# A two-layer decoder on one core: one expert's pieces in another order, the last routing steps moved forward, the first contexts loaded in the stage before

**Profiler page.** The page is one execution under the profiler, slowest core; times in us unless marked ns, Lnnn a source line. Parts: engine busy times, 40 slices in busy tenths (PEclk is TensorE's granted clock), DMA queues, the critical chain, the costliest instruction groups (busy, mean ns, idle before and its releaser), DMA issues. The chain is left out here.

```text
span 1845.9 us, 36898 instructions
## 1 busy us (share of the span) xinstructions
PE 1648.0 (89%) x12703; PEld 1361.0 (74%) x12703; DVE 1114.3 (60%) x2665; ACT 888.3 (48%) x2544; POOL 576.5 (31%) x896
## 2 busy tenths in 40 slices
PE   5997599999998786799999759999999879999988
PEld 3665467777776475688888647777777679999986
DVE  4776467777776443477776535666666434444446
ACT  2333256555555142255555534444444346666644
POOL 2112222433443243322221021323222256444413
PEclk8998699999998898799999879999999989999999
DMA  8000323443350353100000030000000032123001
GB/s 250 0 0 1 117 76 118 128 126 126 126 168 11 131 176 107 28 11 14 14 11 1 1 110 17 18 16 12 18 18 1 1 136 70 69 82 124 1 1 40
DMA packets 87274, 114.25 MB, mean 62 GB/s; under 512 B 4788, under 2 KB 76680, under 8 KB 86888
## 3 DMA queue, kind: packets, MB, share of 16 engines
q1 hardware_dynamic: 82008, 99.56, 16.9%
q0 software_dynamic: 5136, 12.98, 2.1%
HBM read 64.68 MB, written 47.84 MB: 61 GB/s over the span
## 5 line engine op out<-in xcount | busy, mean ns | idle before, releaser
L1027 ACT ACTIVATE c_probs<-ps,c_negmax 112x375 f32<-112x375 f32 x256 | 143.7, 581 | 2.1 <-DVE c_negmax L1126 2.1
L1224 PEld LDWEIGHTS ps<-const,c_probs 112*125 112x125 f32 x768 | 97.8, 193 | 48.1 <-DVE c_pT L1142 27.5
L1126 DVE TENSOR_REDUCE c_negmax<-ps 112x2 f32<-112x750 f32 x128 | 114.2, 934 | 25.6 <-PE ps L1255 25.6
L1224 PE MATMUL ps<-const,c_probs 112*125 112x112 f32 x768 | 115.9, 288 | 3.6 <-ACT c_probs L1027 2.4
L1924 PE MATMUL ps<-xnT,s_qkv 128*128 128x224 f32 x512 | 112.3, 369 | 4.6 <-ACT e_gate_up L1717 4.1
L1733 ACT ACTIVATE s_probs<-ps,s_negmax 112x112 f32<-112x112 f32 x256 | 86.7, 365 | 37.1 <-DVE s_negmax L1791 37.1
L1924 PEld LDWEIGHTS ps<-xnT,s_qkv 128*128 128x128 f32 x512 | 96.1, 196 | 10.7 <-ACT e_gate_up L1717 5.7
L1312 PE MATMUL ps<-parts 128*125 128x256 f32 (+1 forms) x480 | 91.0, 327 | 5.5 <-DVE X L1077 2.4
L2846 DVE TENSOR_TENSOR e_hid_low<-xnT,e_hid_high 128x528 fp32r<-128x528 f32 x56 | 41.5, 742 | 84.6 <-ACT e_hid_high L2763 84.6
L1015 ACT COPY c_pT<-ps 125x672 f32<-125x672 f32 x64 | 46.1, 720 | 84.7 <-PE ps L1224 84.7
L2536 PE MATMUL ps<-const,c_probs 112*125 112x112 f32 x384 | 66.1, 282 | 18.3 <-DVE c_pT L2360 13.0
(11 more groups left out here) (468 smaller groups left out, 5109.9 us busy)
## 6 DMA issues: line engine op xcount, KB each, us to landing
expert_rows<-d_zero SPq DMA_DIRECT2D x16, 2240.0 KB, 11.5
c_ctx_in<-in_ctx SPq DMA_DIRECT2D x32, 375.0 KB
e_x_in<-expert_rows SPq DMA_DIRECT2D x43, 128.0 KB, 2.1
expert_rows<-e_y POOLq DMA_DIRECT2D x43, 128.0 KB, 2.1
e_w_gate_even<-in_L_ffn_w_gate SPq DMA_DIRECT2D x4, 1024.0 KB, 5.0
e_w_fc_even<-in_L_ffn_w_c_fc SPq DMA_DIRECT2D x4, 1024.0 KB, 7.4
e_w_proj_even<-in_L_ffn_w_c_proj SPq DMA_DIRECT2D x4, 1024.0 KB, 10.4
c_kv<-in_L_ffn_w_gate SPq DMA_DIRECT2D x4, 1024.0 KB, 5.1
```

The source lines that it names most:

```text
L1027: last = nc.scalar.activation(probs[:, g % 2, r, :], ps[:T, r, 0:S], ACT.Exp, bias=negmax[:, par, h:h + 1], accum_out=sums[:, par, h:h + 1])
L1126: nc.vector.tensor_reduce(negmax[:, par, h:h + 3:2], ps[:T, 2 * piece:2 * piece + 2, 0:S], AX.X, ALU.max, negate=True).then_inc(max_done, 1)
L1224: last = nc.tensor.transpose(ps[:KC, BANK_PT + r % 2, k * T:(k + 1) * T], probs[:, g % 2, r, k * KC:(k + 1) * KC], ident[:T, :T])
```

**Timings so far.**

| | before |
|---|---|
| median of 3 runs, us | 1842.51 |
| lowest and highest, us | 1840.54, 1845.58 |
| profiled execution, own time, us | 1847.91 |
| its span, us | 1845.9 |
| TensorE matmul busy in the span | 1648.0 us (89%) |
| VectorE, ScalarE, GpSimd busy | 1114.3 (60%), 888.3 (48%), 576.5 (31%) us |
| mean granted TensorE clock | 0.948 of full speed |
| DMA, mean | 62 GB/s |

**Task.**

```python
x = x + L0_attn(layernorm(x))
x = x + L0_xattn(layernorm(x), ctx_1024)
x = x + L0_ffn(layernorm(x))
x = x + L1_attn(layernorm(x))
x = x + L1_xattn(layernorm(x), ctx_1024)
x = x + L1_ffn(layernorm(x))

# L0_ffn: a router over 16 experts of hidden width 128, top 2, and one shared expert for every row
router_logits = sigmoid(x @ gate_w + gate_b)
expert_values, expert_indices = top_k(router_logits, k=2)
expert_values = expert_values / sum(expert_values)
out = x + mlp(x, shared_wg, shared_wu, shared_wd) + weighted sum of the two experts

# L1_xattn: both sides are normalised, 8 heads of 64
cn = layernorm(context)
kv = cn @ Wkv
k, v = split(kv, 2)

# L1_ffn: 8 experts of hidden width 1024, top 2, each with 26 slots for each sequence
h = einp2 @ w_c_fc + b_c_fc
g = einp2 @ w_gate + b_gate
o = silu(h * g) @ w_c_proj + b_c_proj
```

**Change tried.** Three places change, none of them in what is computed.

1. Layer zero's last routing. The shared expert's products, in pieces, stand between other steps of the cross attention's tail. The gate products of sequence B - 2 come with the first step of the tail, those of B - 1 at its end, and the scatter of B - 2 is in the tail as well; `experts_0` begins with the ranks of B - 1.
2. Layer one's first contexts. A class `ContextEntry` holds their buffers and is made before self attention; the first two contexts are loaded and the first is normalised there. Of the key and value weights, ScalarE and GpSimd split the key half, VectorE the value half, and TensorE waits for the split at the first key product instead of at the start.
3. Layer one's first expert. GpSimd splits piece 7 ahead of the one-hot of the last sequence, the last ranks are taken a step sooner, and ScalarE rounds the second expert's pieces in the middle of a step.

The diff, cut to its core:

```diff
@@ SharedExpert
-    def up(self, pe, k, n):
+    def up(self, pe, k, n, parts=(0, 1)):
...
-        for c in range(2):
-            last = nc.tensor.matmul(self.bank(k, n), self.w.gate_up[:, E0, c, n * I0:(n + 1) * I0], x[:, c, :], start=(c == 0), stop=(c == 1))
-        last.then_inc(self.up_mm, 1)
+        for c in parts:
+            nc.tensor.matmul(self.bank(k, n), self.w.gate_up[:, E0, c, n * I0:(n + 1) * I0], x[:, c, :],
+                             start=(c == 0), stop=(c == 1)).then_inc(self.up_mm, 1)
@@ context_attention_0, gpsimd
             dispatch.scatter(pool, B - 4, 0)
+            dispatch.total(pool, B - 3, 1)
+            dispatch.scatter(pool, B - 3, 1)
             norm_power(nc, sh, pool, ln, B)
-            dispatch.total(pool, B - 3, 1)
             dispatch.keep_own(pool, B - 1, 1, side_done, steps.before(B - 1) + len(steps.now(B - 1)) + 3)
+            dispatch.total(pool, B - 2, 0)
             dispatch.keep_rows(pool, B - 2, 0)
             dispatch.add_rows(pool, B - 1, 1, xn_ready)
-            dispatch.scatter(pool, B - 3, 1)
-            dispatch.total(pool, B - 2, 0)
+            dispatch.scatter(pool, B - 2, 0)
@@ context_attention_0, scalar
-            copy_second(B * UNITS - 1)
+            copy_second(B * UNITS - 1, 0)
+            dispatch.exps(act, B - 2)
             shared.silu(act, 0)
             shared.silu(act, 1)
-            dispatch.exps(act, B - 2)
+            dispatch.exps(act, B - 1)
@@ context_attention_0, vector: the last unit of the last sequence, and the tail
+                closing = isinstance(b, int) and b == B - 1 and g == UNITS - 1
+                if closing:
+                    dispatch.place_rows(dve, B - 4, 0)
+                    dispatch.choose(dve, B - 3, 1, ("sigmoid", "best", "hot"))
...
+                if closing:
+                    inverse_sums(B, 1)
...
-            inverse_sums(B, 1)
-            evacuate("inverse", end, B, None)
-            dispatch.place_rows(dve, B - 4, 0)
+            evacuate("inverse_gate", end, B, None)
             scale_heads(B, end + 1)
-            shared.multiply(dve, 0)
-            dispatch.choose(dve, B - 3, 1, ("sigmoid", "best"))
+            dispatch.place_rows(dve, B - 3, 1)
+            dispatch.choose(dve, B - 2, 0, ("sigmoid", "best"))
             evacuate("result", end + 1, B, None)
             statistics(B, end + 2)
-            dispatch.choose(dve, B - 3, 1, ("hot",))
+            dispatch.choose(dve, B - 2, 0, ("hot",))
             normalise(B, 1)
+            shared.multiply(dve, 0)
+            evacuate("rows", end + 2, B, None)
             shared.multiply(dve, 1)
-            evacuate("rows", end + 2, B, None)
-            evacuate("gate", end + 3, B, None)
-            dispatch.place_rows(dve, B - 3, 1)
+            evacuate("gate", end + 3, B + 1, None)
+            dispatch.place_rows(dve, B - 2, 0)
             shared.add(dve, 0)
-            dispatch.choose(dve, B - 2, 0, ("sigmoid", "best", "hot"))
+            dispatch.choose(dve, B - 1, 1, ("sigmoid", "best", "hot"))
             shared.add(dve, 1)
@@ context_attention_0, tensor: the tail
+            transposes(UNITS - 1, 1, 0)
+            side("inverse_gate", end, B, 1)
+            values(B * UNITS - 1, 1, UNITS - 1)
             pe.wait_ge(sh.w_loaded["experts0"], 16 * dispatch.w.n_loads)
-            shared.up(pe, 0, 0)
-            pe.wait_ge(pT_ready, 2 * B * UNITS - 1)
-            transposes(UNITS - 1, 1)
-            side("inverse", end, B, None)
+            shared.up(pe, 0, 0, (0,))
+            side("result", end + 1, B, None)
+            shared.up(pe, 0, 0, (1,))
             shared.up(pe, 0, 1)
-            values(B * UNITS - 1, 1, UNITS - 1)
-            shared.up(pe, 1, 0)
-            side("result", end + 1, B, None)
-            shared.up(pe, 1, 1)
+            shared.up(pe, 1, 0, (0,))
+            side("rows", end + 2, B, 1)
+            shared.up(pe, 1, 0, (1,))
+            shared.up(pe, 1, 1, (0,))
+            side("gate", end + 3, B + 1, 0)
+            shared.up(pe, 1, 1, (1,))
             shared.down(pe, 0)
-            side("rows", end + 2, B, 1)
-            side("gate", end + 3, B, 1)
             shared.down(pe, 1)
@@ experts_0, sync, gpsimd, scalar, vector, tensor
             sp.wait_ge(plan_ready, 1)
+            at = loaded_values(sp, 1, 0, REGIONS * ROWS - TILE)
             for u in range(2):
                 sp.wait_ge(dispatch.scattered[u], 16 * B)
...
-            dispatch.scatter(pool, B - 2, 0)
             dispatch.keep_rows(pool, B - 1, 1)
...
-            dispatch.exps(act, B - 1)
             for k in range(2):
                 shared.silu(act, k)
...
-            for q in (B - 1, B):
-                gated(q)
+            dve.wait_ge(gate_mm, 1)
+            dispatch.biased(dve, B)
+            dispatch.place_rows(dve, B - 1, 1)
...
-            dispatch.gate(pe, B - 1, 1).then_inc(gate_mm, 1)
-            up(0)
-            pe.wait_ge(dispatch.logits_taken, B)
             dispatch.gate(pe, B, 0).then_inc(gate_mm, 1)
             pe.wait_ge(dispatch.totals_ready, B + 1)
             nc.tensor.matmul(ps[:T, BANK_PLAN, 0:E0], sh.c("ones")[:T, :], dispatch.totals[:, 1, :], start=True, stop=True).then_inc(counts_mm, 1)
-            up(1)
+            up(0)
             pe.wait_ge(table_ready, 1)
...
+            up(1)
@@ the new class
+class ContextEntry:
...
+    def load(self, sp, q, u):
+        src = self.sh.ins["ctx_1024"].rearrange("b (j p) d -> b p j d", p=KC)
+        sp.dma_start(self.ctx_in[:, u, :, :], src[q]).then_inc(self.loaded[u], 16)
+
+    def statistics(self, dve, q, u):
...
+        for j in range(NK):
+            last = nc.vector.bn_stats(self.stats[:, j, :], self.ctx_in[:, u, j, :])
...
+    def power(self, pool, q):
+        pool.wait_ge(self.var_ready, q + 1)
+        self.nc.gpsimd.tensor_tensor(self.rstd[:, :], self.veps[:, :], self.sh.c("minus_half")[:KC, 0:NK], ALU.pow).then_inc(self.rstd_ready, 1)
+
+    def rows(self, dve, q, u):
...
@@ self_attention_1, sync, gpsimd, vector
+            for u in range(2):
+                entry.load(sp, u, u)
...
+                if i == B - 2:
+                    entry.power(pool, 0)
...
+                if i == B - 3:
+                    entry.statistics(dve, 0, 0)
+                if i == B - 2:
+                    entry.rows(dve, 0, 0)
@@ context_attention_1
-            for u in range(2):
-                sp.dma_start(ctx_in[:, u, :, :], src[u]).then_inc(ctx_loaded[u], 16)
...
-            pool.wait_ge(kv_rounded, 1)
-            nc.gpsimd.tensor_tensor(kv_low[:, :, :], w.kv[:, :, :], kv_high[:, :, :].bitcast(F32), ALU.subtract).then_inc(kv_split, 1)
+            pool.wait_ge(kv_rounded, 2)
+            nc.gpsimd.tensor_tensor(kv_low[:, :, 0:512], w.kv[:, :, 0:512], kv_high[:, :, 0:512].bitcast(F32), ALU.subtract).then_inc(kv_split, 1)
...
-            nc.scalar.copy(kv_high[:, :, :], w.kv[:, :, :]).then_inc(kv_rounded, 1)
+            nc.scalar.copy(kv_high[:, :, 0:512], w.kv[:, :, 0:512]).then_inc(kv_rounded, 2)
...
+            nc.vector.tensor_copy(kv_high[:, :, 512:1024], w.kv[:, :, 512:1024]).then_inc(values_rounded, 1)
+            dve.wait_ge(values_rounded, 1)
+            nc.vector.tensor_tensor(kv_low[:, :, 512:1024], w.kv[:, :, 512:1024], kv_high[:, :, 512:1024].bitcast(F32),
+                                    ALU.subtract).then_inc(kv_split, 1)
...
+                        if first(i + 1):
+                            pe.wait_ge(kv_split, 2)
...
-            pe.wait_ge(kv_split, 1)
@@ experts_1, gpsimd, scalar, vector
                 split_piece(0, 6)
+                split_piece(0, 7)
                 dispatch.one_hot(pool, LAST, (slots_mm, 2))
-                split_piece(0, 7)
...
+                    if half == 1 and j >= 3:
+                        act.wait_ge(piece_used, s - 2)
+                        round_piece(0, j + AHEAD - 1)
...
-                    if half == 1 and j >= 2:
+                    if s == 2 * NJ - 1:
                         round_piece(0, j + AHEAD)
...
-                    if s == 5:
+                    if s == 4:
                         take_ranks(LAST, 1)
```

More of the change, by code:

```diff
@@ L660, in banks @@
     def banks(self, bank):
-        side = self.sh.ps[:T, bank, :]
+        side = self.sh.ps[:T, bank, 4 * T:]
         self.logits_bank, self.rank_bank = side[:, 0:E0], side[:, E0:2 * E0]
@@ L815, in bank @@
     def bank(self, k, n):
-        return self.sh.ps[:, 2 * k + n, 0:self.G * T]
-    def up(self, pe, k, n):
+        return self.sh.ps[:, 2 * (1 - k) + n, 0:self.G * T]
+    def up(self, pe, k, n, parts=(0, 1)):
         nc, at = self.nc, self.start + k * self.G
         x = self.sh.xnT[:, :, at:at + self.G, :].rearrange("p c b t -> p c (b t)")
-        for c in range(2):
-            last = nc.tensor.matmul(self.bank(k, n), self.w.gate_up[:, E0, c, n * I0:(n + 1) * I0], x[:, c, :], start=(c == 0), stop=(c == 1))
-        last.then_inc(self.up_mm, 1)
+        for c in parts:
```

(90 more changed lines are left out.)

22 lines of the change are left out of this document (9 added, 13 removed).

**Forecast.** Light traffic and no single engine setting the time; TensorE waits at three hand-overs, each worth the wait that ends last. 3 + 6 + 3.7 = 12.7 us off 1842.5 gave about 1830 us, 1821 to 1837 in 8 of 10 cases.

**Outcome.** Run time went down by 0.78%.

| | before | after |
|---|---|---|
| median of 5 runs beside each other, us | 1842.51 | 1827.96 |
| lowest and highest, us | 1839.59, 1846.41 | 1826.12, 1830.59 |
| profiled execution, own time, us | 1847.91 | 1826.12 |
| its span, us | 1845.9 | 1824.5 |
| mean granted TensorE clock | 0.948 | 0.953 |

The ratio of the times is 0.9922, with a 95% interval of 0.9904 to 0.994: 14.6 us faster, against 12.7 forecast.

The account below looks back on a forecast made before the run.

Parts of the forecast that it names:

- First step: Into layer zero's experts: last gating round moved into the attention's tail, scatter a round sooner; 3 us of 6.0 claimed.
- Second step: Into layer one's cross attention: query product starts near 1071, 6.5 us sooner, less 0.5 for normalising; 6 us claimed.
- Third step: Layer one's first expert: TensorE's wait for piece 7's low part goes once it is made before the one-hot; 3.7 us.
- way to the other side: Tail grows a gating round, tile waits for weights, contexts lengthen self attention: some 10 us return, about 1840 us; same 0.08.

**Why the prediction was right in sum and wrong in its terms.**

The kernel became 14.6 us faster (1842.5 to 1828.0 us), where 12.7 were forecast. **The main cause is the third part, the other order of work around layer one's first expert.** Alone on the kernel before it took 9.9 us off (ratio 0.994, interval 0.9923 to 0.9957); the changed kernel without it was not measurably faster than the kernel before (0.9994, 0.9981 to 1.0007). The forecast had given this part only 3.7 of 12.7 us. Set at equal time at the lower of TensorE's two clocks ("at equal clock" from here on; the fit is told below), the third part alone is worth 6.8 of 10.0 us. The sum came out because terms missed on both sides: that it lies 1.9 us from the measured gain is luck.

**First step, the routing: forecast 3 us, alone not measurable (0.9997, 0.9986 to 1.0008).** The prediction took one gating round of 6.0 us out of the way into layer zero's experts and let the weights of self attention, on the same DMA queue, bound the gain. (The product that it took for the end of the round, at 626.55 us, is one for the ranks and not the next gate product.) The direction was right: from the heads of the last but one sequence to the ninth tile it is 2.3 us shorter with this part alone. What the prediction had wrong is the wait that ends next: not the weights but the shared expert's adds on VectorE, which TensorE waits for too. In the kernel before they ended at 636.1 us, and TensorE could have gone on at 637.8, 1.9 us before the load released it at 639.72; with this part alone the first tile comes 2.0 us sooner behind the weights' issue. In the changed kernel the load was issued 11.2 instead of 16.6 us behind the weights, and it landed at 633.1; but the adds ended at 633.3, and the first tile's transposes start 1.67 us after them, as in all five traces with this part. The waiting moved to work that the prediction left out of the sum.

On the queue itself, the Trainium skill, page "DMA: Bandwidth & Descriptors", section "Two DMAs through the same engine are not ordered", says that within one queue of one DMA engine the descriptors start in order but are pipelined, and that nothing orders DMAs across the engines. By that a small load need not wait until a large one ahead of it has landed. The trace agrees as far as it goes: the tile's load was issued at 630.3 us while the weights, issued at 619.1 and 13.6 us under way, were landing until 632.7, and it took 2.8 us, where it took 2.1 without traffic ahead of it; a load that starts only when the weights have landed would by these numbers be there at 634.8 and not at 633.1. In the three traces that record it, the load landed 0.3 to 0.4 us behind the weights; that it can pass them no run here shows.

**Second step, the contexts: forecast 6 us, alone not measurable (1.0001, 0.9988 to 1.0015).** The mechanism was right at the place that the prediction read: the idle 9.0 us ahead of the first query product fell to 2.6, and the hand-over became 5.2 to 6.6 us shorter. The failed term is the price, put at 0.5 us for the normalising. The price was the loads, which the prediction, calling the traffic light, put at nothing: issued at the start of self attention, they hold the first gathered rows, for which VectorE waits 15.5 instead of 12.5 us. With only a wait of SyncE put ahead of these loads the gather's wait was 12.3 us again, so the loads are the cause; whether the whole gains by that wait stays open (ratio 0.9911 with it, 0.9922 without, overlapping). That leaves 2 to 3.5 us in the traces; the hand-over's own share at the lower clock fell from 22.0 to 18.6 us in the changed kernel, so part of this is clock, and at equal clock the runs of this part alone show 1.2 us. Beside the third part it was worth 2 to 5 us, with overlapping intervals.

**Third step, the first expert: forecast 3.7 us, alone 9.9.** The wait for the low part of piece 7 was read rightly and is gone; that swap of two lines, by itself, was worth 5.0 us (0.9975, 0.9961 to 0.9989), or 1.9 (standard error 0.5) at equal clock. The prediction stopped there and gave no value to the part's other edits: two of ScalarE's order and VectorE's earlier ranks. With all of them two more waits change. In the last sequence of the cross attention, six rounding copies of ScalarE had stood ahead of the exponentials for which TensorE waited; with the copies done earlier that wait is 1.04 instead of 2.86 us. In the second half of the first expert ScalarE now rounds in the middle of a step, no longer ahead of the next one's work, and the wait for the hidden rows' low part falls from 2.3 us to 0.2 with this part alone. But 1.9 us of it, 0.2 before, then stand in the first half: over the whole expert it is 2.1 us instead of 2.5 (1.0 with all three parts). With the swap of two lines alone the waits for the exponentials and in the second half stayed (2.86 and 2.5 us).

Over the first expert TensorE waited 11.3 us before, 7.2 with this part alone and 5.9 with all three. With this part alone that is 4.1 us, 3.7 of them for piece 7, and 1.8 of the exponentials: 5.9, near the 6.8 us that its runs show at equal clock. Edit by edit the sum does not come out: the swap took away 3.5 us of waits for 1.9 us at equal clock, the other three edits 2.4 us of waits for 4.9. These three were not timed apart, so that the part is the main cause is shown, and what each of its edits is worth stays open.

**What no step held: the clock.** TensorE spent 188 us at the lower of its two clocks before and 170 after, and one such us costs 0.37 us over all the runs, so some 6.6 us of the difference go with the clock and 10.0 with the rest, the waits above all (16.6 together against all 59 runs of the kernel before, 14.6 against those taken beside it). The Trainium skill, page "TensorE: Matmul & The Clock Gate", section "Terms", takes the penalty as the throttled time times 1 - K/N (K of every N clock pulses passed), which is 0.5 us for each us at half clock. The runs here show 0.37, and the measured figure decides. The time at the lower clock falls as parts are joined: 181.5 us with the third part alone, 179.8 and 175.7 with the first or second beside it, 170.2 with all. Which part lowers it stays open. As to where, there is one trace of each kernel: from 580 us to the start of layer one's self attention (the end of layer zero's cross attention, and its experts) the kernel before took 151.4 us at a mean clock of 0.86 and the changed one 142.1 at 0.92, that is some 42 and 23 us at the lower clock, nearly all of the difference between these two executions.

The prediction's way to the other side, an attention tail grown by a gating round, a tile still waiting for the weights and context work that lengthens self attention, did not occur as a whole; of its three conditions only the last was seen, with 3.0 us, and through the loads and not the normalising.

**What to carry to other kernels.**

A reordering touches the waits of every engine whose order it changes: list each moved instruction with the one that now stands behind it or no longer does, and price all of them, the one-line edits too. A wait that ends last hides others that end just before it, so the gain of a hand-over is bounded by the next one (here 1.9 us behind the wait that was read), and a load moved earlier has to be priced against what is urgent where it lands. When a change has several parts, time each alone and left out, and set the runs beside each other at equal granted clock.

**What the runs showed of the hardware.**

The spread of this kernel's times goes mostly with TensorE's clock. Over 59 runs of the kernel before, the time and the mean granted clock go together with a correlation of -0.85: 1848.4 us at 0.946 to 0.947 (5 runs), 1846.1 at 0.948 (22), 1844.2 at 0.949 to 0.950 (23) and 1840.7 at 0.951 to 0.952 (9). That is 8 us, more than half of what this change brought, without any change of code. In one pair of traces, with equal idle time, the same 194 products of the same stretch took 28.0 us at a clock of 1.00 and 30.9 at 0.89.
